# Mixer: the reciprocal roots of all mean squares in one GpSimd operation, read by column

### What is the reference?

```python
def _rmsnorm(x, scale):
    rms = lax.rsqrt(mean(x * x, axis=-1, keepdims=True) + 1e-6)
    return clip(scale * (x * rms), -60000.0, 60000.0)

xn = _rmsnorm(x, norm_scale)
xc = causal_conv(xn, conv_w, 4 taps) + conv_b
xc = xc * sigmoid(xc)
dt_raw, v, gate_raw = split(xc @ in_proj_w, 3)
dt = clip(softplus(dt_raw + dt_bias), 0.001, 2.0)
v_in = rope(v) * dt
# scan over chunks of 64: decays exp(-cumsum(dt)), weighted sums, carries
out = residual + (mix_heads(scan(v_in, dt)) * sigmoid(gate_raw)) @ out_proj_w
```

### What was edited?

GpSimd makes the roots of all 32 columns in one operation before its first turn, into the tensor `inv` (free again by then), and has no front stage any more. `minus_half` has 32 columns in place of 4. ScalarE waits for the roots once, at the first sequence, and takes as the scale of each tile the column of `inv` that belongs to it, by a register address in the loop. GpSimd's smallest lag is then 1, so two pairs of its turns are in its loop, where there was one.

```diff
-    minus_half = cut.take(TILES)
+    minus_half = cut.take(NT)
...
-    rstd = cut.take(2, TILES)
...
-    rstd_ready, xr_ready = count("rstd_ready", 1), count("xr_ready", 1)
+    rstd_ready, xr_ready = sem("rstd_ready"), count("xr_ready", 1)
...
     @block.gpsimd
-        def front_stage(s):
-            def norm():
-                if first(s, 0):
-                    pool.wait_ge(ms_made, 4)
-                at = s.index * TILES
-                given = ms[:, at:at + TILES] if isinstance(at, int) else ms[:, bass.ds(at, TILES)]
-                nc.gpsimd.tensor_tensor(rstd[:, s.par], given, minus_half, ALU.pow).then_inc(rstd_ready.sem, 1)
-
-            return {"norm": norm}
...
-                shift_chain.link(nc.gpsimd.tensor_tensor(rstd1, var1, minus_half, ALU.pow))
+                shift_chain.link(nc.gpsimd.tensor_tensor(rstd1, var1, minus_half[:, 0:TILES], ALU.pow))
...
-        slots(pool, [(3, output_stage), (2, scan_stage), (1, project_stage), (0, front_stage), (5, scatter_stage)])
+        pool.wait_ge(ms_made, 4)
+        nc.gpsimd.tensor_tensor(inv, ms, minus_half, ALU.pow).then_inc(rstd_ready, 1)
+        slots(pool, [(3, output_stage), (2, scan_stage), (1, project_stage), (5, scatter_stage)])
...
     @block.scalar
         def front_stage(s):
             def normed():
-                act.wait_ge(rstd_ready.sem, rstd_ready.upto(s))
+                if first(s, 0):
+                    act.wait_ge(rstd_ready, 1)
                 for j in range(TILES):
-                    ins = nc.scalar.activation(xr[:, j], token_rows(s, j)[:, 0], ACT.Copy, scale=rstd[:, s.par, j:j + 1])
+                    at = s.index * TILES + j
+                    scale = inv[:, at:at + 1] if isinstance(at, int) else inv[:, bass.ds(at, 1)]
+                    ins = nc.scalar.activation(xr[:, j], token_rows(s, j)[:, 0], ACT.Copy, scale=scale)
                 ins.then_inc(xr_ready.sem, 1)
```

### What did one profiled run look like?

How to read it: one execution, slowest core, us unless ns; L and a number is a source line. 1 busy time by engine, 2 the same in 40 slices (tenths; PEclk the granted TensorE clock), 3 DMA queues, 4 the chain that set the end, 5 groups by cost and what they waited for, 6 DMA issues and landing times. The chain is left out here.

```text
span 1237.5 us, 17686 instructions
## 1 busy us (share of the span) xinstructions
PE 1009.3 (82%) x5184; PEld 790.6 (64%) x5185; DVE 815.8 (66%) x1852; ACT 545.7 (44%) x775; POOL 530.0 (43%) x497
## 2 busy tenths in 40 slices
PE   2788898979898898988457777777637999999996
PEld 2566676758676676766323444444436989999996
DVE  3557687776868687866468888889842445554554
ACT  2544445453553445453154555554214344444441
POOL 2142626263352626354137758888730222222222
PEclk9788998988898898999578888888667999999998
DMA  7100000000000000000070000000025611111110
GB/s 231 23 1 14 1 15 1 6 10 0 14 0 14 1 14 0 5 10 1 3 275 0 1 0 18 17 17 18 30 73 197 219 50 34 34 34 41 33 34 5
DMA packets 31012, 46.16 MB, mean 37 GB/s; under 512 B 4653, under 2 KB 24750, under 8 KB 30704
## 3 DMA queue, kind: packets, MB, share of 16 engines
q1 hardware_dynamic: 21360, 31.47, 8.6%
q0 software_dynamic: 3408, 8.43, 1.8%
q10 hardware_dynamic: 6192, 5.68, 1.8%
HBM read 34.38 MB, written 11.05 MB: 37 GB/s over the span
## 5 line engine op out<-in xcount | busy, mean ns | idle before, releaser
L933 PE MATMUL l_bank<-l_split 128*128 128x512 f32 (+1 forms) x624 | 151.4, 387 | 9.9 <-DVE l_split L789 7.0
L2063 PE MATMUL moe_hidden<-l_buffers,xres 128*128 128x128 f32 x1248 | 150.3, 280 | 0.6 <-ACT xres L1994 0.6
L2063 PEld LDWEIGHTS moe_hidden<-l_buffers,xres 128*128 128x128 f32 x1248 | 147.0, 197 | 1.0 <-ACT xres L1994 1.0
L2072 PE MATMUL moe_out<-l_buffers 128*128 x624 | 141.0, 379 | 0.0
L933 PEld LDWEIGHTS l_bank<-l_split 128*128 128x128 f32 x624 | 112.4, 209 | 40.4 <-issue 16.9
L2072 PEld LDWEIGHTS moe_out<-l_buffers 128*128 128x128 f32 x624 | 115.6, 190 | 14.2
L1762 PE MATMUL l_bank<-l_buffers 128*128 128x512 f32 x192 | 102.2, 683 | 13.5 <-issue 6.2
L742 DVE SCALAR_TENSOR_TENSOR l_buffers<-l_bank,l_buffers 128x511 f32<-128x511 f32 (+2 forms) x120 | 89.0, 748 | 36.0 <-ACT l_buffers L577 33.2
L2000 ACT ACTIVATE l_buffers<-l_buffers 128x1024 f32<-128x1024 f32 x39 | 41.2, 1057 | 159.4 <-DVE l_buffers L2018 159.4
L1964 POOL TENSOR_TENSOR l_buffers<-l_buffers 128x1 f32<-128x1 f32 x39 | 22.2, 569 | 187.3 <-DVE l_buffers L2034 187.3
L506 POOL TENSOR_TENSOR l_buffers<-l_buffers 128x512 f32<-128x512 f32 x32 | 64.6, 2020 | 62.6 <-DVE l_buffers L832 62.3
(11 more groups left out here) (263 smaller groups left out, 2201.5 us busy)
## 6 DMA issues: line engine op xcount, KB each, us to landing
l_buffers<-in_w SPq DMA_DIRECT2D x16, 1024.0 KB, 6.4
l_buffers<-slots ACTq DMA_DIRECT2D x39, 129.0 KB, 2.2
xres<-in_x SPq DMA_DIRECT2D x1, 3584.0 KB, 16.8
l_buffers<-in_w_in SPq DMA_DIRECT2D x1, 1160.0 KB, 8.3
l_buffers<-in_tables SPq DMA_DIRECT2D x1, 1032.0 KB, 8.4
l_buffers<-l_buffers SPq DMA_DIRECT2D x8, 128.0 KB, 2.2
l_split<-l_own_hi SPq DMA_DIRECT2D x8, 128.0 KB
l_split<-l_own_lo SPq DMA_DIRECT2D x8, 128.0 KB
```

The lines of the kernel that those rows point to most:

```text
L933: ins = mm(ps, a, b, start=(i == 0), stop=(i + 1 == len(pairs)))
L2063: ins = mm(hidden_t[s.par][:, f * P:(f + 1) * P], w1_now[:, s.par, k * FF + f * P:k * FF + (f + 1) * P], x_t[:, s.par, k], start=(k == 0), ...
L2072: ins = mm(outs[s.par][:, 0:D], h_t[:, s.par, f], weights[:, bass.ds(e * EXPERT_COLS + (KD * FF + f * D), D)], start=(f == 0), stop=(f == ...
```

### How long did it take before?

| what | value |
|---|---|
| median of 3 runs | 1252.2 us |
| profiled execution, its own time | 1239.27 us |
| its span | 1237.5 us |
| granted TensorE clock, mean | 0.886 |
| before 618 us (layer 0): VectorE busy | 421.23 us |
| 745 to 778 us (one turn of the mixer): VectorE busy | 29.25 of 33.00 us |
| the same turn: GpSimd busy | 26.98 us |
| the same turn: ScalarE busy | 18.08 us |
| the same turn: TensorE busy | 25.04 us |
| 900 to 1237.5 us (the experts almost alone): TensorE busy | 297.71 us |

### What was predicted before the run?

The prediction took VectorE, almost without a gap, to pace the mixer's turns. Its sum was -15.5 us of idle time + 5.5 of stalls + 4.1 of head = -5.9 us, giving 1246 us, range 1236 to 1256.

### Faster or slower?

The edit saved 1.4% of the run time.

The changed kernel takes 1233.4 us (median of 4 runs, 1231.01 to 1238.62) against 1251.7 us for the kernel before in the same session: the ratio is 0.986, 95% interval 0.982 to 0.990. In a second session it was 1236.5 against 1252.4 us, ratio 0.989 (0.984 to 0.993). So the gain is 18.3 us in the first session and 15.9 us in the second, where 6 were forecast.

What follows compares the result with a forecast made beforehand.

Steps and rivals of the forecast that it cites:

- a ceiling of 15.5 us: Mixer: the most the change can gain, VectorE's idle time of 12.1 us plus 3.4 us, as its own work doesn't change.
- new stalls of VectorE: Mixer, two early turns and perhaps one more: the earlier GpSimd product stalls small VectorE operations, two to three times, 5.5 us.
- a longer head: Before the first rows are scaled: the 32-column root takes 5.1 us, 4.1 us more than before, all of it paid.
- the wait for GpSimd, not ScalarE's own load: Mixer: ScalarE waits 29.3 us, in six turns, for GpSimd's root before scaling rows; ScalarE isn't what paces a turn.
- 12.1 us before the scan: Mixer: VectorE's idle time waiting for the GpSimd product of line 1369, counted as winnable.
- 3.4 us before the clip: Mixer: VectorE's idle time at the clip, counted as winnable.

### Why was the prediction wrong in its size?

The forecast was a gain of 6 us, 1246 us in a range of 1236 to 1256 us: a ceiling of 15.5 us, less 5.5 us for new stalls of VectorE, less 4.1 us for a longer head. Measured were 1233.4 us, a gain of 18.3 us, and 15.9 us in a second session (ratios 0.986, 0.982 to 0.990, and 0.989, 0.984 to 0.993). The mixer, where the change acts, gained 12.1 us of that in the traces (the mean of two executions of each kernel, from the last root of layer 0 to the mixer's last variance).

**The main cause is the wait.** ScalarE scaled the rows of a new sequence only after GpSimd's root, and that root stood in GpSimd's queue behind all products of the turn before; the exponential that GpSimd's next product needs stood behind the row scaling. In the turn whose gain is largest, 5.33 us passed on GpSimd between its last product of one turn and the first of the next, and 1.92 us after the change. Five turns of the mixer, from VectorE's scan in turn 2 to that in turn 7, took 156.4 us before and 143.8 us after. With the root still made in each turn but nobody waiting for it they took 146.0 us, with the wait kept and the root gone 149.8 us, and with both put back into the changed kernel 156.8 us, at a time of 1.004 of the kernel before (1.001 to 1.007). Dropping the wait wins 10.8 of the 13.0 us between both and neither; dropping the root after that wins 2.2. Counted the other way round, the root is worth 7.0 us as long as ScalarE waits for it, since it then lies in the chain.

**That the wait for GpSimd, not ScalarE's own load, was the thing to look at: right.** So was its size on VectorE. The prediction took VectorE's idle time for what could be won, 12.1 us before the scan and 3.4 us before the clip. After the change 1.2 us and none are left, and 1.0 us of a new wait: 13.3 of 15.5 us came.

**That the earlier product would add 5.5 us of stalls: this is the step that failed.** I counted what each VectorE operation took above the shortest one of its line and shape in any of the traces, where it was over 0.3 us. In turns 2 to 7, which repeat in both kernels, these stalls took 31.4 and 31.3 us before, 30.6 and 30.5 us after: 0.9 and 0.8 us less, not 5.5 more. One of the stalls foretold came, 2.0 us in turn 3. But the operation on 4 columns before the variance, which stood 2.1 and 1.9 us in the sixth and seventh turn, stood 0.6 and 0.5 us, because GpSimd had gained more than VectorE and was nearly through with its product when VectorE came to it. Behind turn 7 the comparison hangs on the execution: the two turns to the ninth held 20.4 and 14.1 us of stalls in the two executions of the kernel before, and 19.1 and 19.0 us after. Over all turns from 2 to 9 that is 2.2 us less than in the first execution and 4.1 us more than in the second. So the forecast stalls are missing where the gain was made; the sign over the whole mixer isn't shown.

**That 15.5 us is a ceiling, since VectorE's own work doesn't change: not sound, but it cost little.** It took the busy time of VectorE for work, and part of that is standing still: an operation on 4 columns takes 0.17 us alone and 2.26 us when it begins beside a product of GpSimd. GpSimd's start moved, and with it how long VectorE stands. The clip too is 0.14 us shorter a turn, 1.67 to 1.53 us. With the 4.4 us of the head added back, the mixer gained 16.5 us, 1.0 us above the ceiling.

**The head: right, 4.1 us expected and 4.4 measured.** The 32-column root took 5.43 us where 5.1 were estimated from the 1-column and 4-column roots, and ScalarE's first row scaling came 9.87 us after the last root of layer 0, where it had come after 5.43. Shortening the head won nothing here, though. With the root made in two operations, 4 columns first, the first scan started 4.0 us earlier, but that kernel took 0.992 (0.989 to 0.996), no less than the change, and ended its mixer at the same moment (276.9 us against 277.0 and 276.8): its stalls in turns 2 to 7 were 35.6 us, 5.0 us more than after the change.

**The sum:** against the first execution of the kernel before, less idle time 13.3, fewer stalls 2.2, a shorter clip 0.8 (six turns), head 4.4 more, makes 11.9 us less, where the traces show 13.4 us for the mixer (290.4 to 277.0). The remaining 1.5 us are not accounted for. Of the 12.6 us less in turns 2 to 7 alone, 10.3 us are less idle time (13.4 to 3.1), 0.9 us fewer stalls, 0.7 us the clip, and 0.7 us not accounted for. Leaving the forecast stalls out of the forecast's own sum gives 15.5 less 4.1, 11.4 us, close to the 12.1 us of the mixer.

**What stays open** is the rest up to the medians, 18.3 and 15.9 us, for the mixer's 12.1 us alone would have given 1239.6 us. The intervals reach down to gains of 12.6 and 8.5 us, so the mixer's part may be all of it, or nearly. The granted clock of TensorE points the same way: in the second session its mean was 0.889 in the five runs of the changed kernel and 0.882 in the thirteen of the kernel before. The runs between 0.886 and 0.890, three of each kernel, took 1235.4 to 1239.2 and 1248.1 to 1249.1 us, on average 11.7 us apart. Whether the change itself raises the clock, or these runs had it by chance, isn't shown. Nor can it be told whether layer 0, which the change doesn't touch, is shorter on average after it: it took 613.8 to 627.0 us in the eight traces of this study.

### What carries over to other kernels?

When one engine waits for a tiny result of another, look at what stands ahead of that result in the other's queue and what stands behind the wait in this one: in this kernel a root of 1.0 us held back an exponential that didn't need it, and taking the root out of the turn, to a place where nobody waits, was worth 12.6 us in five turns. If only one can be had, drop the wait, not the work: without the wait these turns took 146.0 us, without the root 149.8. Before charging a change with new stalls, look for old ones that it may dissolve: compare each small operation with the shortest of its kind, since the busy time of an engine that stalls beside another is no floor.

### What did the hardware show beyond the forecast?

VectorE and GpSimd hold each other up by whole operations, in both directions. Timeline of the kernel before, one turn on from the one shown, GpSimd's rows first and then VectorE's:

```profile
802.11 1.04 POOL L1386 TENSOR_TENSOR l_buffers<-l_buffers 128x4 f32<-128x4 f32 x1 [0.24 <-DVE l_buffers L1655]
803.23 1.90 POOL L1388 TENSOR_TENSOR l_buffers<-l_buffers 128x4 f32<-128x4 f32 x1
805.08 2.34 POOL L1356 TENSOR_TENSOR l_buffers<-l_buffers 128x1024 f32<-128x1024 f32 x1
...
802.84 2.29 DVE L1600 TENSOR_TENSOR_SCAN l_buffers<-l_buffers 128x1024 f32<-128x1024 f32 x1
805.16 3.35 DVE L1603 SCALAR_TENSOR_TENSOR l_buffers<-l_buffers 128x1024 f32<-128x1024 f32 x1
```

GpSimd's product of 4 columns (L1388, 0.21 us in the turn before) takes 1.90 us and ends with VectorE's scan, at 805.13. Then VectorE's operation of 1.23 us (L1603 in turn 4) takes 3.35 us, beginning 0.08 us after GpSimd's product of 2.34 us. The Trainium skill, "SBUF — State Buffer", section "Who interferes with whom", says that VectorE in a two-port mode, or with two inputs in SBUF against a GpSimd operation that reads SBUF, shares a port pair with GpSimd that goes to whoever starts first for the whole operation. These two rows agree, and many of the stalls are near 2 us, about the length of a product (2.34 us). One row doesn't fit so simply: the scan began 0.31 us before GpSimd's root L1386 ended and still took 2.29 us, as in most turns. A difference of less than 0.1 us in the start of two operations can be worth a stall of 2 us in a turn: in the kernel with the root made in two operations, a product that began 0.06 us ahead of an operation on 16 columns held it for 2.31 us.

One kernel can fall into different arrangements of these stalls. The last two turns of the kernel before took 59.4 us in one execution (31.0 and 28.4) and 55.5 us in the other (28.8 and 26.7).
